# A decoder layer in one fused kernel: feed-forward orders changed, weighted values turned in two parts, q/k and v copied from two banks, residuals of four pairs added on TensorE

## Chip, cores and metric

One core of a Trainium2 chip runs the whole kernel in one launch. The metric is the device time of one execution in microseconds (us); shown are several runs and their median. Lower is better.

## What is computed

```
x = layernorm(x + attention(x))               # L=4, batch 256, E=256, 16 heads of 16, causal over the 4 positions
x = layernorm(x + ssm(ctx, z=x))              # 4 sequences of 256 steps, 256 channels, 16 states
x = layernorm(x + ffn(x))                     # weights and activations rounded to integers

attention: qkv = x @ Wqkv.T; softmax(q.k/4) over earlier positions; sum of v; @ Wo.T
ssm:       state_n = state_n * exp(delta*A_n) + (delta*u)*B_n   (a scan over the 256 steps, for n in 0..15)
           y = sum_n state_n * C_n + D*u;  y = y * silu(z)
ffn:       xq = round(x / s), s = max|x|/127 + 1e-5 for each token; weights rounded to -1, 0, 1
           h = silu(xq@Wgate.T * s*wg) * (xq@Wup.T * s*wu);  h rounded the same way;  out = hq@Wdown.T * scales
```

## The kernel before

The 1024 tokens are eight tiles of 128 (t = 0..7), two tiles for each of the four positions or sequences (a pair, p or l = 0..3). All orders are written out by hand: each engine has its own program in `build`, and the engines meet at semaphores only. A wait stands in an engine's queue, so everything behind it on that engine waits too.

**The scan loop.** The state-space part is 32 units: state n = i % 16 of half c = i // 16 (sequences 0 and 1, then 2 and 3). A unit i goes through all engines:

- TensorE, `b_row(i)` (L297): one row of B spread over 128 partitions into `p_r`, the first bank of `p_g`. It waits for `s_dbu`, that is for `inject(i-1)`.
- VectorE, `inject(i)` (L1096): times `du`, into two banks of `p_b`; then `scan(i)` (L1104). The program in step i is `inject(i+1)`, `scan(i)`, and then whatever else VectorE has in that step.
- ScalarE, `decays(i)` (L629): two exponentials, at most two units ahead of the scan.
- GpSimd, `times_c(i)` (L913): the state times a row of C that a DMA brought, into `cs`.
- TensorE, `sum_state(i)` (L315): adds `cs` to `p_y` by a matmul with the identity. In step j TensorE does `b_row(j+1)`, `sum_state(j-3)` and then an extra piece of other work.

**What is threaded into the loop.** Everything else goes into chosen steps of these five programs: the q/k/v products of six tiles (`qkv_tile`, L250, steps 0 to 3, into `p_y` across its two banks, one copy of 768 columns by `qkv_out`, L567), those of tiles 6 and 7 (`query_key`, `value`, steps 13 to 16), scores and softmax, the weighted values, which `turn_o(l)` (L335) turns and adds up over positions with plain matmuls against the identity, `out_proj(l)` (L344), the turning of y (`turn_y`, L352, in transpose mode), residuals, layer norms and the rounding of the weights. All of these pass through one bank, `p_x`, the second bank of `p_g`, one after the other. Residual 1 (`residual1`, L1134: x1 = x_sb + p_x) and residual 2 (`residual2`, L1142: x2 = x1 + turned y) are VectorE's. For pair 2 of the first norm and pairs 0 and 1 of the second, and pair 3 of the first, ScalarE computes the statistics afterwards: `stats` (L669 to L675) copies each tile of a pair with a running sum (`s_tsum`), then squares it around the mean (`s_ssq`); GpSimd's `root_act` makes the factors and ScalarE's `standardise1`/`standardise2` (L660, L685) apply them. In step 14 ScalarE does `standardise1(0)`, `standardise1(1)` before `query_key_out(6)`.

**After the loop.** Eight feed-forward tiles go through a pipeline of all engines. TensorE: `gate_mm(t)` (L369, into `p_g`), `up_mm(t)` (L376, into the first half of `p_b`), `turn(t)` (L475), `down(t)` (L491). ScalarE: `gates(t)` (L805, silu), `scaled(t)` (L814), `turned(t)` (L822). VectorE: `products(t)` (L1247, gate times up), `largest(t)` (L1252), `quantised(t, r)` (three small scale operations, with the residual and the sums of tile r between them). GpSimd: `out_scale(t)` (L1021), `ints(t)` (L1017). `gates(t)` waits for `products(t-2)`, `up_mm(t)` for `products(t-1)`, and `products(t)` for `scaled(t-2)`, whose input lies where it writes. At the start of this part the last two pairs are still on their way: `gated(1)` (L1155) makes y of the second half, for which ScalarE's `z_gates(1)` and the last `sum_state` are needed; y is turned, `residual2(2)`, `residual2(3)` and `moments2` follow on VectorE, `root(3, ...)` and `root(4, ...)` (L927 to L930) on GpSimd, and then `standardise2`, the tokens' scales (L1162 to L1169), `rounded` (L705), `x_ints` (L956), `turn_x` (L361) and `x_out` (L710), before tiles 4 to 7 can start.

ScalarE's order there, before:

```
z_gates(1); gates(0); gates(1); scaled(0); gates(2); turned(0); gates(3)
standardise2(2); standardise2(3); rounded(2); rounded(3); scaled(1); x_out(1); turned(1)
gates(4); scaled(2); turned(2); scaled(3)
for t in 5..8: gates(t) if t < 8; scaled(t-1); turned(t-2)
```

## Time and profile before

| | us |
|---|---|
| median of 3 runs | 211.54 |
| lowest, highest | 209.97, 213.77 |
| the profiled execution | 211.47 |
| its span, first to last instruction | 209.8 |

| engine | busy us | share of the span |
|---|---|---|
| TensorE (PE) | 158.2 | 75% |
| VectorE (DVE) | 177.1 | 84% |
| ScalarE (ACT) | 149.5 | 71% |
| GpSimd (POOL) | 135.7 | 65% |

How to read it: the profile is one execution. Times in its rows are in us from the span's start. PEld is TensorE's loading of the stationary operand, which overlaps PE. A float32 matmul appears as two records. A bracket such as [1.07 <-PE p_g L297] says that the engine was idle for 1.07 us before this instruction and that the last thing it waited for was what PE did at line 297. "PEclk" is the granted clock of TensorE, 1.00 being 2.4 GHz and 0.50 being 1.2 GHz. About 1.7 us of the execution lie outside the span.

### The profile page before, as it was taken

To read this page: it belongs to the slowest core of one execution; us is meant where nothing else is said; L and a number is where in the kernel's file an instruction comes from. 1 tells how busy PE (TensorE), PEld (TensorE's weight loads), DVE (VectorE), ACT (ScalarE), POOL (GpSimd) and SP (SyncE) were. 2 spreads that over 40 slices of the span, in tenths; PEclk is the share of its full clock that TensorE was granted. 3 is DMA by queue.
4 is the path that set the end of the run, shared out by engine and by line. 5 is a ranking of instruction groups with operands and counts; after the bars stand their busy time and mean duration, and the time that the engine had idled before them with its cause. 6 is when DMAs were issued, how large, how long until landed. Compare 5 with 4: busy or idle time off the path is not lost.

```text
span 209.8 us, 2036 instructions
## 1 busy us (share of the span) xinstructions
PE 158.2 (75%) x600; PEld 81.9 (39%) x600; DVE 177.1 (84%) x208; ACT 149.5 (71%) x224; POOL 135.7 (65%) x130
## 2 busy tenths in 40 slices
PE   8867788999998496988976665797869823949670
PEld 7312344443365143445531221773424411626350
DVE  1598898979999999897999999769976948769984
ACT  6698986378999236999994867438875356768760
POOL 7000089557799788979999899916990154039943
PEclk9999999999999969999997999699999995799998
DMA  5999351222222111221111212121000000000112
GB/s 141 352 432 417 87 167 62 55 100 50 73 79 55 50 50 52 69 84 50 50 50 50 93 57 50 70 84 49 2 0 2 0 0 0 3 0 25 50 41 84
DMA packets 7977, 16.70 MB, mean 80 GB/s; under 512 B 1016, under 2 KB 2304, under 8 KB 7456
## 3 DMA queue, kind: packets, MB, share of 16 engines
q1 hardware_dynamic: 7968, 16.59, 23.4%
q8 instruction: 4, 0.07, 0.1%
q14 instruction: 5, 0.04, 0.1%
HBM read 15.47 MB, written 1.11 MB: 79 GB/s over the span
## 4 chain that ended last, share of the span: by engine, by line
DVE 33%; PE 22%; ACT 20%; issue 12%; POOL 12%; POOLq 0%; DVEq 0%; ACTq 0%
DVE state L1104 13%; POOL cs L913 6%; PE p_y L315 5%; DVE p_b L1096 5%; ACT decay L629 4%; PE p_y L250 4%; ACT wraw L650 3%; PE p_g L335 3%; DVE cs L1247 2%; DVE hmax L1252 2%; DVE delta L1072 2%; PE p_b L239 2%; PE p_g L344 2%; ACT x L660 2%; ACT qkv L567 2%
## 5 line engine op out<-in xcount | busy, mean ns | idle before, releaser
L913 POOL TENSOR_TENSOR cs<-state,c_ring 128x1024 f32<-128x1024 f32 (+1 forms) x32 | 74.7, 2338 | 39.9 <-DMA c_ring<-bc_dram 22.0
L1104 DVE TENSOR_TENSOR_SCAN state<-decay,p_b 128x1024 f32<-128x1024 f32 x32 | 72.8, 2279 | 0.6 <-ACT decay L629 0.5
L315 PE MATMUL p_y<-cs,ident 128*128 128x512 f32 x128 | 62.3, 612 | 0.2 <-ACT qkv L567 0.2
L1096 DVE TENSOR_TENSOR p_b<-du,p_g 128x1024 f32<-128x1024 f32 x32 | 39.1, 1223 | 10.4 <-PE p_g L297 9.7
L629 ACT ACTIVATE decay<-delta,a_neg 128x510 f32<-128x510 f32 x64 | 42.4, 711 | 4.0 <-DVE state L1104 3.9
L315 PEld LDWEIGHTS p_y<-cs,ident 128*128 128x128 f32 x128 | 24.6, 194 | 20.7 <-issue 18.0
L297 PE MATMUL p_g<-bc,sel 96*128 96x512 bf16 x32 | 12.3, 385 | 13.6 <-DVE p_b L1096 12.6
L376 PE MATMUL p_b<-wq,qkv 128*128 128x512 bf16 x32 | 9.1, 410 | 7.6 <-DVE cs L1247 7.6
L1017 POOL TENSOR_SCALAR wraw<-state 128x1024 bf16<-128x1024 f32 x7 | 7.3, 1043 | 10.5 <-ACT state L814 10.5
L1247 DVE TENSOR_TENSOR cs<-u,p_b 128x1024 f32<-128x1024 f32 x8 | 9.8, 1220 | 5.1 <-ACT u L805 3.1
L805 ACT ACTIVATE u<-p_g,gscale 128x1024 f32<-128x1024 f32 x8 | 8.9, 1109 | 5.7 <-PE p_g L369 5.7
L297 PEld LDWEIGHTS p_g<-bc,sel 96*128 96x128 bf16 x32 | 3.1, 97 | 25.1 <-DVE p_b L1096 21.9
L335 PE MATMUL p_g<-ident,prod 128*128 128x128 f32 x72 | 10.4, 311 | 3.2 <-POOL prod L896 2.3
L250 PE MATMUL p_y<-wqkv_sb,xt_sb 128*128 128x512 f32 (+1 forms) x32 | 11.3, 495 | 1.9 <-ACT qkv L567 1.9
L335 PEld LDWEIGHTS p_g<-ident,prod 128*128 128x128 f32 x72 | 9.9, 223 | 5.7 <-issue 3.1
L814 ACT ACTIVATE state<-cs,magic,hr 128x1024 f32<-128x1024 f32 (+1 forms) x9 | 10.2, 1139 | 2.6 <-DVE hr L1266 2.5
L890 POOL TENSOR_TENSOR prod<-qkv 128x1024 f32<-128x1024 f32 (+1 forms) x5 | 10.7, 2148 | 0.0
L369 PE MATMUL p_g<-wq,qkv 128*128 128x512 bf16 x32 | 8.3, 382 | 3.0 <-ACT u L805 2.4
L250 PE MATMUL p_g<-wqkv_sb,xt_sb 128*128 128x512 f32 (+1 forms) x20 | 8.7, 561 | 2.1 <-ACT qkv L571 2.1
L660 ACT ACTIVATE x<-x,nmr,rstd 128x256 f32<-128x256 f32 x8 | 4.3, 591 | 8.3 <-POOL nmr L938 5.2
L1252 DVE TENSOR_REDUCE hmax<-cs 128x1 f32<-128x1024 f32 x8 | 9.7, 1216 | 0.2
L896 POOL TENSOR_TENSOR prod<-qkv,sc 128x1024 f32<-128x1024 f32 (+1 forms) x5 | 8.8, 1758 | 0.2
(176 smaller groups left out, 278.6 us busy)
## 6 DMA issues: line engine op xcount, KB each, us to landing
c_ring<-bc_dram SPq DMA_DIRECT2D x32, 256.0 KB, 3.0
xt_sb<-xt SPq DMA_DIRECT2D x2, 512.0 KB, 6.9
x_sb<-x SPq DMA_DIRECT2D x1, 1024.0 KB, 8.4
wraw<-wgate SPq DMA_DIRECT2D x1, 1024.0 KB, 10.4
wraw<-wup SPq DMA_DIRECT2D x1, 1024.0 KB, 12.2
wraw<-wdown SPq DMA_DIRECT2D x1, 1024.0 KB, 14.0
out<-decay SPq DMA_DIRECT2D x8, 128.0 KB, 1.9
wqkv_sb<-wqkv SPq DMA_DIRECT2D x1, 768.0 KB, 6.2
```

What stands on the lines that cost most here:

```text
L250: mm = pe.matmul(dst, xt_sb[:, e, t * P:(t + 1) * P], wqkv_sb[:, e, lo:hi], start=(e == 0), stop=(e == 1))
L297: pe.matmul(p_r, sel[:, i % DS, :], bc3[:, cols(i // DS)], start=True, stop=True).then_inc(s_brep, 1)
L315: mm = pe.matmul(p_y[:, cols(h)], ident[:], cs[:, i % CSLOTS, cols(h)], start=(n == 0), stop=(n == DS - 1))
L335: mm = pe.matmul(p_x[:, e * 2 * P + tt * P:e * 2 * P + (tt + 1) * P], prod[:, VSLOT[l] + m, tt * E + e * P:tt * E + (e + 1) * P], ident[:] ...
L629: ins = act.activation(decay[:, k, h, :, 1:S], delta[:, h, cols(c)].rearrange("p (b s) -> p b s", b=2)[:, :, 1:S], ACT.Exp, scale=a_neg[:, ...
L814: act.activation(qf[k][:, part], hid[k][:, part], ACT.Identity, scale=hr[:, k:k + 1], bias=magic[:]).then_inc(s_qf, 1)
L890: pool.tensor_tensor(prod[:, slot:slot + n, :].rearrange("p m (h e) -> p m h e", h=2), qs[:, m:m + n, :, E:2 * E], qs[:, l:l + 1, :, 0:E]. ...
L913: pool.tensor_tensor(cs[:, k, 0:n * BANK].rearrange("p (h t) -> p h t", h=n), state[:, b, 0:n * BANK].rearrange("p (h t) -> p h t", h=n), ...
L1096: dve.tensor_tensor(inj(i).rearrange("p (h t) -> p h t", h=HALF), du[:, :, cols(i // DS)], p_r.unsqueeze(1).to_broadcast([P, HALF, BANK]), ...
L1104: dve.tensor_tensor_scan(state[:, i % STATES, :], decay[:, i % 2].rearrange("p h b s -> p (h b s)"), inj(i), 0.0, ALU.mult, ALU.add).then_ ...
L1247: dve.tensor_tensor(hid[k], gate[:, k, :], p_b[:, 0:2 * BANK], ALU.mult).then_inc(s_hid, 1)
L1252: link(dve.tensor_reduce(hmax[:, k:k + 1], hid[k], AX.X, ALU.max, apply_absolute_value=True))
```

## The change

1. **q/k and v in two banks.** `qkv_tile` signals after the q/k columns (bank 0 of `p_y`) and after the v columns (bank 1); ScalarE copies them one after the other, and the next tile's q/k product waits only for the copy of q/k.
2. **Weighted values in two parts.** `turn_o(2)` and `turn_o(3)` are done one token tile at a time, in two steps of the loop; `out_proj(2)` and `out_proj(3)` go one step later.
3. **Residuals on TensorE.** For pairs 2 and 3 of the first residual `out_proj` adds x by a matmul with the identity; for pairs 0 and 1 of the second `turn_y_add` replaces the transposes by plain matmuls and adds x1 in the same way. ScalarE's `stats` then copies from `p_x` into x1 or x2 with the sum, where it copied x1 or x2 into a scrap tile; TensorE waits for that copy (`s_tsum`) where it waited for the residual. VectorE's four residuals are gone.
4. **Orders.** In step 14 `query_key_out(6)` comes ahead of the two `standardise1`; `weight_out(1)` moves from step 20 to 23. After the loop ScalarE does `gates(0)` first and `z_gates(1)` behind it, `gates(3)` behind `scaled(1)`, and the orders of tiles 4 to 6 change on TensorE and ScalarE. GpSimd computes the two `root` ahead of `out_scale(1)`.

```diff
             def qkv_tile(t):
-                qkv_piece(t, p_y[:, 0:BANK], 0, BANK)
+                if t > 2:
+                    pe.wait_ge(s_qk_sb, t - 2)
+                qkv_piece(t, p_y[:, 0:BANK], 0, BANK).then_inc(s_qk_mm, 1)
+                if t > 2:
+                    pe.wait_ge(s_qkv_sb, t)
                 qkv_piece(t, p_y[:, BANK:3 * E], BANK, 3 * E).then_inc(s_qkv, 1)
...
-            def turn_o(l):
+            def turn_o(l, tiles=(0, 1)):
                 pe.wait_ge(s_pv, l)
-                for tt in range(2):
+                for tt in tiles:
...
+                    if l >= 2:
+                        mm = pe.matmul(p_x[:, tt * E:(tt + 1) * E], ident[:], x_sb[:, 2 * l + tt, :], start=False, stop=True)
                 mm.then_inc(s_oproj, 1)
...
+            def turn_y_add(p):
+                for tt in range(2):
+                    for h in range(HALF):
+                        pe.matmul(p_x[:, tt * E + h * P:tt * E + (h + 1) * P], y[:, h, p * S + tt * P:p * S + (tt + 1) * P],
+                                  ident[:], start=True, stop=False)
+                        mm = pe.matmul(p_x[:, tt * E + h * P:tt * E + (h + 1) * P], ident[:],
+                                       x1[:, 2 * p + tt, h * P:(h + 1) * P], start=False, stop=True)
                 mm.then_inc(s_yt, 1)
...
                 if j == 17:
                     pe.wait_ge(s_qkp_sb, 4)
-                    turn_o(2)
+                    turn_o(2, (0,))
                 if j == 18:
+                    turn_o(2, (1,))
+                if j == 19:
                     out_proj(2)
                 if j == 20:
                     pe.wait_ge(s_yz, 1)
-                    pe.wait_ge(s_res1, 3)
-                    turn_y(0, p_x)
+                    pe.wait_ge(s_tsum, 2)
+                    turn_y_add(0)
...
                 if j == 26:
-                    pe.wait_ge(s_x2, 2)
-                    turn_o(3)
+                    pe.wait_ge(s_tsum, 6)
+                    turn_o(3, (0,))
                 if j == 27:
+                    turn_o(3, (1,))
+                if j == 28:
                     out_proj(3)
...
             down(0)
+            for p in (2, 3):
+                turn_x(p, p_t[:, (p - 2) * E:(p - 1) * E])
             pe.wait_ge(s_hid, 3)
             up_mm(3)
-            for p in (2, 3):
-                turn_x(p, p_t[:, (p - 2) * E:(p - 1) * E])
-            pe.wait_ge(s_x2, 4)
+            pe.wait_ge(s_x2, 2)
             turn(1)
...
             def qkv_out(t):
+                act.wait_ge(s_qk_mm, t - 1)
+                act.activation(qkv[:, t, 0:BANK], p_y[:, 0:BANK], ACT.Copy).then_inc(s_qk_sb, 1)
                 act.wait_ge(s_qkv, t + 1)
-                act.activation(qkv[:, t, :], p_y[:, 0:3 * E], ACT.Copy).then_inc(s_qkv_sb, 1)
+                act.activation(qkv[:, t, BANK:3 * E], p_y[:, BANK:3 * E], ACT.Copy).then_inc(s_qkv_sb, 1)
...
             def stats(a, p, n):
 
+                for t in range(2 * p, 2 * p + 2):
+                    act.activation(a[:, t, :], p_x[:, (t % 2) * E:(t % 2 + 1) * E], ACT.Copy,
+                                   accum_out=tsum[:, t:t + 1]).then_inc(s_tsum, 1)
+                act.wait_ge(s_tsum, 2 * n)
                 if n > 1:
                     act.wait_ge(s_ssq, 2 * (n - 1))
...
+            gates(0)
+            standardise1(3)
             z_gates(1)
-            gates(0)
             gates(1)
             scaled(0)
             gates(2)
             turned(0)
-            gates(3)
...
             scaled(1)
+            gates(3)
...
                 if t < NT:
-                    out_scale(t)
                     if t == 1:
                         root(3, 4, 2, nmr2, s_nmr)
                         root(4, 6, 2, nmr2, s_nmr)
+                    out_scale(t)
```

The order of TensorE's rows in steps 17 to 21 of the loop before (rows of weighted values are L335, of the output projection L344, of turned y L352; each `b_row` is L297):

```order
L335 MATMUL p_g<-ident,prod 128x128 x12
L297 MATMUL p_g<-bc,sel 128x512
L315 MATMUL p_y<-cs,ident 128x512 x2
L344 MATMUL p_g<-wo_sb,xt_sb 128x256 x4
L297 MATMUL p_g<-bc,sel 128x512
L315 MATMUL p_y<-cs,ident 128x512 x2
L297 MATMUL p_g<-bc,sel 128x512
L315 MATMUL p_y<-cs,ident 128x512 x2
L352 MATMUL p_g<-ident,y 128x128 x4
```

and the same place in the changed kernel, where the lines are L341, L351 and L355, L368 and L370, and each `b_row` is L302:

```order
L341 MATMUL p_g<-ident,prod 128x128 x6
L302 MATMUL p_g<-bc,sel 128x512
L321 MATMUL p_y<-cs,ident 128x512 x2
L341 MATMUL p_g<-ident,prod 128x128 x6
L302 MATMUL p_g<-bc,sel 128x512
L321 MATMUL p_y<-cs,ident 128x512 x2
L351 MATMUL p_g<-wo_sb,xt_sb 128x256 x2
L355 MATMUL p_g<-x_sb,ident 128x256
L351 MATMUL p_g<-wo_sb,xt_sb 128x256 x2
L355 MATMUL p_g<-x_sb,ident 128x256
L302 MATMUL p_g<-bc,sel 128x512
L321 MATMUL p_y<-cs,ident 128x512 x2
```

The twelve matmuls of the weighted values are now six and six with a `b_row` between them, the projection is one step later, and two matmuls with the identity have come into it.

ScalarE right after the loop, before (L710 is `x_out(0)`, L660 `standardise1(3)`, L680 `z_gates(1)`, L805 the gates):

```order
L710 ACTIVATE qkv<-p_g 128x4x256
L660 ACTIVATE x<-x,nmr,rstd 128x256 x2
L680 ACT_TABLE_LOAD
L680 ACTIVATE sz<-x 128x1024
L805 ACTIVATE u<-p_g,gscale 128x1024 x2
L814 ACTIVATE state<-cs,magic,hr 128x1024
```

and in the changed kernel (L738, L687, L708 and L832 are the same four):

```order
L738 ACTIVATE qkv<-p_g 128x4x256
L832 ACT_TABLE_LOAD
L832 ACTIVATE u<-p_g,gscale 128x1024
L687 ACTIVATE x<-x,nmr,rstd 128x256 x2
L708 ACTIVATE sz<-x 128x1024
L832 ACTIVATE u<-p_g,gscale 128x1024
L841 ACTIVATE state<-cs,magic,hr 128x1024
```

The first gate now stands ahead of the normalisation of pair 3 and of its silu; the table load stands ahead of that gate.

## Rows read from the trace of the kernel before

**Rows 1.** The page: busy time, the chain that ended last, the scan's group.
```profile
PE 158.2 (75%) x600; PEld 81.9 (39%) x600; DVE 177.1 (84%) x208; ACT 149.5 (71%) x224; POOL 135.7 (65%) x130
...
DVE 33%; PE 22%; ACT 20%; issue 12%; POOL 12%; POOLq 0%; DVEq 0%; ACTq 0%
...
L1104 DVE TENSOR_TENSOR_SCAN state<-decay,p_b 128x1024 f32<-128x1024 f32 x32 | 72.8, 2279 | 0.6 <-ACT decay L629 0.5
```

**Rows 2.** Windows: stretch, length, busy PE, PEld, DVE, ACT, POOL; PEclk, DMA.
```profile
24.00:40.00 16.00, 13.25 (x40) 6.61 (x40) 14.23 (x9) 11.98 (x16) 10.20 (x5) 1.00 0.41 116
...
99.00:132.50 33.50, 22.79 (x60) 9.64 (x60) 33.04 (x26) 26.41 (x59) 31.95 (x22) 0.95 0.18 60
...
176.00:200.00 24.00, 17.63 (x129) 10.77 (x130) 20.14 (x43) 16.80 (x17) 13.96 (x24) 0.90 0.05 17
```

**Rows 3.** Timeline, `qkv_tile(4)` on TensorE: start, us, engine, operation, idle before.
```profile
29.47 2.85 PE L250 MATMUL p_y<-wqkv_sb,xt_sb 128*128 128x512 f32 x8 [0.68 <-ACT qkv L567]
```

**Rows 4.** Groups by line and shape, ScalarE: copies of 768, 512 and 256 columns.
```profile
L567 ACT ACTIVATE qkv<-p_y 128x768 f32<-128x768 f32 x4 | 3.2, 804 | 2.6 <-PE p_y L250 2.6
...
L571 ACT ACTIVATE qkv<-p_g 128x512 f32<-128x512 f32 x2 | 1.1, 574 | 0.0
...
L575 ACT ACTIVATE qkv<-p_g 128x256 f32<-128x256 f32 x2 | 0.7, 374 | 0.0
```

**Rows 5.** Timeline, steps 14 and 15, and GpSimd in step 22.
```profile
80.47 2.07 ACT L660 ACTIVATE x<-x,nmr,rstd 128x256 f32<-128x256 f32 x4 [3.03 <-POOL nmr L930]
...
84.52 1.23 DVE L1096 TENSOR_TENSOR p_b<-du,p_g 128x1024 f32<-128x1024 f32 x1 [1.07 <-PE p_g L297]
...
119.53 2.37 POOL L913 TENSOR_TENSOR cs<-state,c_ring 128x1024 f32<-128x1024 f32 x1 [0.81 <-DVE state L1104]
```

**Rows 6.** Timeline, steps 18 to 20: projection, a residual, turned y.
```profile
99.32 1.99 PE L344 MATMUL p_g<-wo_sb,xt_sb 128*128 128x256 f32 x8 [0.79 <-ACT xt_sb L641]
...
104.91 0.66 DVE L1134 TENSOR_TENSOR x<-x_sb,p_g 128x512 f32<-128x512 f32 x1
...
105.71 0.63 PE L352 MATMUL p_g<-ident,y 128*128 128x128 f32 x4 [0.35 <-DVE x L1134]
```

**Rows 7.** Timeline, weighted values turned: pair 1, pair 3, and what waited.
```profile
61.41 2.05 PE L335 MATMUL p_g<-ident,prod 128*128 128x128 f32 x16 [0.51 <-DVE x L1134]
...
132.65 5.44 PE L335 MATMUL p_g<-ident,prod 128*128 128x128 f32 x32 [2.31 <-POOL prod L896]
...
138.34 1.23 DVE L1096 TENSOR_TENSOR p_b<-du,p_g 128x1024 f32<-128x1024 f32 x1 [3.54 <-PE p_g L297]
```

**Rows 8.** Timeline, the end of the loop: first gate product, first gate, `gated(1)`.
```profile
151.70 1.02 PE L369 MATMUL p_g<-wq,qkv 128*128 128x512 bf16 x4 [0.18 <-issue]
...
156.59 1.10 ACT L805 ACTIVATE u<-p_g,gscale 128x1024 f32<-128x1024 f32 x1
...
162.25 1.23 DVE L1155 TENSOR_TENSOR y<-p_y,sz 128x1024 f32<-128x1024 f32 x1 [1.36 <-PE p_y L315]
```

**Rows 9.** Timeline, moments, `out_scale(1)`, `standardise2(2)`, `products(2)`.
```profile
166.59 0.15 DVE L1130 BATCH_NORM_AGGREGATE mv<-bn 128x2 f32<-128x6 f32 x1
...
169.10 0.19 POOL L1021 TENSOR_TENSOR oscale<-hs,wscale 128x1 f32<-128x1 f32 x1 [5.80 <-DVE hs L1256]
...
170.79 1.09 ACT L685 ACTIVATE x_sb<-x_sb,nmr,rstd 128x256 f32<-128x256 f32 x2 [1.72 <-POOL nmr L930]
...
175.33 1.22 DVE L1247 TENSOR_TENSOR cs<-u,p_b 128x1024 f32<-128x1024 f32 x1
```

**Rows 10.** Timeline, `scaled(2)` and the products of tiles 4, 6 and 7.
```profile
182.79 1.23 ACT L814 ACTIVATE state<-cs,magic,hr 128x1024 f32<-128x1024 f32 x1
...
184.05 1.22 DVE L1247 TENSOR_TENSOR cs<-u,p_b 128x1024 f32<-128x1024 f32 x1 [1.74 <-ACT state L814]
...
192.90 1.22 DVE L1247 TENSOR_TENSOR cs<-u,p_b 128x1024 f32<-128x1024 f32 x1
...
196.56 1.22 DVE L1247 TENSOR_TENSOR cs<-u,p_b 128x1024 f32<-128x1024 f32 x1
```

More of the change, by code:

```diff
@@ L337, in turn_o @@
                                            start=(m == 0), stop=(m == l))
-                mm.then_inc(s_ot, 1)
+                if tiles[-1] == 1:
+                    mm.then_inc(s_ot, 1)
             def out_proj(l):
@@ L451, in _ @@
                     pe.wait_ge(s_yz, 1)
-                    pe.wait_ge(s_res1, 3)
-                    turn_y(0, p_x)
+                    pe.wait_ge(s_tsum, 2)
+                    turn_y_add(0)
                 if j == 21:
-                    pe.wait_ge(s_x2, 1)
-                    turn_y(1, p_x)
+                    pe.wait_ge(s_tsum, 4)
+                    turn_y_add(1)
                 if j == 23:
@@ L536, in _ @@
             down(1)
+            pe.wait_ge(s_gate, 5)
+            gate_mm(5)
             turn(2)
-            for t in range(5, NT):
+            pe.wait_ge(s_hid, 5)
+            up_mm(5)
+            down(2)
+            turn(3)
+            for t in range(6, NT):
                 gate_up(t)
+                down(t - 3)
                 turn(t - 2)
-                down(t - 3)
             turn(NT - 2)
@@ L766, in _ @@
                     weight_round(i - 16)
-                if i == 18:
+                if i == 19:
                     o_out(2)
-                if i in (19, 20, 25):
-                    weight_out((19, 20, 25).index(i))
+                if i in (19, 23, 25):
+                    weight_out((19, 23, 25).index(i))
+                if i == 20:
+                    act.wait_ge(s_oproj, 3)
+                    stats(x1, 2, 1)
                 if i == 21:
-                    act.wait_ge(s_res1, 3)
-                    stats(x1, 2, 1)
+                    act.wait_ge(s_yt, 1)
+                    stats(x2, 0, 2)
                 if i == 22:
-                    act.wait_ge(s_x2, 1)
-                    stats(x2, 0, 2)
+                    act.wait_ge(s_yt, 2)
+                    stats(x2, 1, 3)
                     standardise1(2)
                 if i == 23:
-                    act.wait_ge(s_x2, 2)
-                    stats(x2, 1, 3)
                     probs(3)
@@ L787, in _ @@
                     ffn_scales(0, 4)
[L788 removed]
+                if i == 28:
                     o_out(3)
[L790 removed]
                     rounded(0)
                     rounded(1)
[L793 to L794 removed]
+                if i == 29:
+                    act.wait_ge(s_oproj, 4)
                     stats(x1, 3, 4)
@@ L797, in _ @@
                     x_out(0, p_x)
-                    standardise1(3)
             def gates(t):
@@ L847, in _ @@
             scaled(2)
+            scaled(3)
+            gates(5)
             turned(2)
-            scaled(3)
-            for t in range(5, NT + 1):
+            scaled(4)
+            turned(3)
+            for t in range(6, NT + 1):
                 if t < NT:
```

39 lines of the change are left out of this document (14 added, 25 removed).

## The prediction

> **What bounds the kernel now.** I read the page first, then windows by stage, then the chain of waits in order of time, then the timeline around each place that the change touches. No engine is full over the span: VectorE is busy for 84% and holds 33% of the chain that ended last, the other engines 12 to 22% each [rows 1]. So the end is set by handoffs, stage by stage:
>
> - Steps 0 to 4 of the loop: TensorE. `qkv_tile(4)` waited 0.68 us for the copy of the tile before [rows 3], and VectorE's next `inject` stood behind it.
> - Steps 14 to 31: VectorE and GpSimd together. From 99 to 132.5 us VectorE was busy for 33.04 of 33.5 us and GpSimd for 31.95 [rows 2]. A step costs VectorE 1.23 + 2.28 = 3.5 us at the least [rows 1, 5]. A gain on one of the two alone is therefore worth little here, and that is my main caution.
> - Step 26: `turn_o(3)` held TensorE for 5.44 us, `b_row(28)` stood behind it, VectorE idled for 3.54 us [rows 7].
> - After the loop: a chain through all engines, with VectorE busy for 20.14 of 24 us from 176 on [rows 2].
>
> **The change, part by part.** The sum is made against the profiled execution (211.47 us: a span of 209.8 and 1.7 outside), which is the median of the runs shown (211.54) to 0.1.
>
> *1. q/k and v in two banks.* The f32 product of 512 columns appears as records 0.43 us apart, of 256 columns 0.21 apart: four of each make the 2.85 us of `qkv_tile` [rows 3]. The q/k copy now runs beside the v product and the v copy beside the next tile's q/k product. What can go is the idle time of about 0.68 us ahead of tiles 3, 4 and 5 and a little ahead of the first `sum_state`, 2.3 us in all. What is added is ScalarE's: two copies take 0.574 + 0.374 = 0.95 us, one takes 0.80 [rows 4], so 0.14 us a tile, 0.6 for four, which is the other end if all of it shows: -0.6. ScalarE is busy for 11.98 of 16 us there [rows 2], with two decays, a table load and a silu between these copies, so the q/k copy will often be late, not the product. I take about half of the ceiling, 1.2. The shift lasts: what follows is a chain of handoffs with no transfer at a fixed time in it.
>
> *2. The middle of the loop.* Four edits, taken together since VectorE and GpSimd both have to gain.
> - Step 14: the q/k copy stood behind `standardise1`, which had kept ScalarE idle for 3.03 us and then ran from 80.47 to 82.5, and VectorE idled 1.07 us for a row of B that stood behind the v product on TensorE, which needs that copy [rows 5]. The copy now falls into ScalarE's idle time. VectorE's 1.07 goes, but ScalarE, which feeds GpSimd's clips in steps 15 to 17, gains its 0.5 only. 0.5 passes on.
> - Three residuals of 0.66 us [rows 6] leave VectorE in steps 19 to 21: 2.0 us. Against this TensorE gets more. `out_proj` has 8 records in 1.99 us [rows 6]; two identity matmuls of 256 columns are 4 more records, 0.85. `turn_y` was 4 transposes in 0.63 us [rows 6]; `turn_y_add` is 8 plain matmuls of 128 columns, as in `turn_o(1)`, 16 records in 2.05 us [rows 7]: 1.4 more. TensorE's step is then b_row 0.2 + sum 1.7 + 2.0 = 4.0, or 4.6 with `out_proj`, against VectorE's 3.5 and its own extra work. VectorE has scores of over 1 us in steps 20 and 21, which cover the turned y; in step 19 it has only the two basic operations, and I expect 1.4 us of idle time behind `out_proj(2)`. VectorE still comes out ahead, but GpSimd can only give its one idle piece, 0.81 us [rows 5]. 0.8 passes on. `turn_o(3)` so starts 0.5 + 0.8 = 1.3 us earlier, its weighted values being GpSimd's.
> - `turn_o(3)`: 32 records took 5.44 us where 16 took 2.05, so some 1.3 us were lost after 2.31 us of idling on TensorE [rows 7]. A half is 16 records: 2.05 + 1.3 = 3.4 us if the loss comes again. `inject(28)` gains 5.4 - 3.4 = 2.0 and the 1.3 of before, 3.2 with a little lost. Then TensorE is the later one twice: the other half makes a step of 2.05 + 1.7 + 0.4 = 4.2, 0.6 over VectorE's 3.5; `out_proj(3)` with its residual, 2.6 + 1.7 + 0.4 = 4.7, costs 1.1. The fourth residual leaves VectorE, 0.7, and an old small wait goes, 0.2.
> - Sum: 3.2 - 0.6 - 1.1 + 0.7 + 0.2 = 2.4 us by the end of the loop.
>
> Bounds: if all of TensorE's added 2 x 0.85 + 2 x 1.4 = 4.5 us shows on VectorE, against 2.6 of residuals and a turning that brings 0.6, it is -1.3. If all of the 3.54 and 1.07 and the four residuals come, it is 3.5 + 1.1 + 2.6 = 7.2, which GpSimd excludes; with its limit the end is about 4.
>
> The Trainium skill bears on this edit: its page "Perfetto Trace Analysis" ("Transposes") says to use a transpose for a logical transposition and not a standard matmul, and "TensorE: Matmul & The Clock Gate" ("Terms") calls the transpose mode 4 times faster for float32. By that, eight plain products in place of two sets of four transposes would be 4 x 0.63 = 2.5 us a pair for turning alone. The trace has a plain f32 turn at 2.05 / 8 = 0.26 us against 0.16 for a transpose, 1.6 times, and I go by the trace; by the rule the result would be a rival, below.
>
> *3. `gates(0)` ahead of `z_gates(1)`.* The first gate product began at 151.70, the gate only at 156.59, behind a normalisation, a table load and a silu that waited for GpSimd's factors; `gate_mm(1)` and both last `sum_state` stood behind it on TensorE, and `gated(1)` began at 162.25 after waiting for them [rows 8]. Now TensorE can go through from 151.70: three groups of four bf16 matmuls (0.86 each by the spacing in 1.02) and three `sum_state` of 1.72 are 7.7, with the last landing 7.9: 159.6. That is 2.6 earlier. The silu for `gated(1)` needs the gate 1.1, normalisation and silu about 1.1 each after a table load, so it is ready some 2 us ahead. I take 2.4. Bounds: 0 (the last `cs` of GpSimd is late instead) and 3.
>
> *4. `root` ahead of `out_scale(1)`.* The moments of pair 2 were ready at 166.74, `out_scale(1)` held the queue until 169.10, `standardise2(2)` began at 170.79 [rows 9]. `root` can start 2.36 us earlier, GpSimd being idle for 5.80 us there [rows 9]. Standardising would end at 171.88 - 2.4 = 169.5, about when VectorE is through with tile 1, so the whole 2.4 reaches `products(2)`. Bounds 0 and 2.4.
>
> *5. Order of tiles 2 to 7.* From `products(2)` to `products(7)` it was 196.56 - 175.33 = 21.2 us [rows 9, 10]; with each step at the last one's 3.66 [rows 10] it is 18.3. Ceiling 2.9. The losses were in tiles 4 and 5: `products(4)` waited 1.74 us for `scaled(2)`, which ScalarE began at 182.79 behind `gates(4)` [rows 10]. In the new order `turn_x` comes ahead of `up_mm(3)`, so `x_out(1)` and `gate_mm(4)` come sooner; but `scaled(2)` still stands behind `gates(4)` and now `turned(1)`, and I leave 0.5 for it: 2.4. Floor 0.
>
> Everything else is free: `weight_out(1)` in step 23 is needed after the loop only.
>
> Sum: 1.2 + 2.4 + 2.4 + 2.4 + 2.4 = 10.8. 211.5 - 10.8 = **200.7 us**. All five act one after the other in time, so they add.
>
> **Rivals.**
> - *A. TensorE binds the middle.* Its added 4.5 us all show, part 2 is -1.3 and not 2.4: 204.4 us. For it: both idle pieces named above are TensorE's. Against: VectorE's scores cover half. 0.15.
> - *B. The tail has another late one.* `products(2)` finds the token scales or `up_mm(3)` late, so part 4 gives 1.2 and part 5 nothing: 204.3 us. For it: five engines, two accounted for by hand. 0.14. A and B together: 208.0 us, 0.10.
> - *C. Plain turning costs four times a transpose.* 2.5 - 1.0 = 1.5 us more for each of two pairs, 203.7 us, the reading of the rule cited above. 0.07.
> - *D. Slower: ScalarE holds `p_x`.* In steps 20, 21, 26 and 30 TensorE now waits for ScalarE's copy, and the next `b_row` is behind that wait; VectorE used to clear `p_x` in 0.66 us. If ScalarE, busy for 26.41 of 33.5 us [rows 2], comes to each copy a whole step (3.5 us) late, it is 4 x 3.5 = 14 us: 214.7. It decides from a mean wait of 10.8 / 4 = 2.7 us on. Against: in these steps ScalarE is one or two units ahead, and its copy replaces a copy that it made anyway. 0.06.
>
> **How the numbers follow.** Forecast 0.48, A 0.15, B 0.14, A and B 0.10, C 0.07, D 0.06. About 2% (4.2 us, below 207.3) is what can be told from no change. Faster by more: 0.48 + 0.15 + 0.14 + 0.07 = 0.84; within: 0.10; slower: 0.06. For the range, the high ends of parts 3 and 5 and of part 2 would take off up to 2.7 more, so 198; upwards it goes past A and B to 206.5 and leaves out part of their joint case and D.
>
> **What would show it.** Right: VectorE's wait ahead of `inject(28)` at 1.5 to 2 us and not 3.5; a new wait of 1 to 1.5 us behind `out_proj(2)` and `out_proj(3)`; the first gate right after the first gate product; `root` right after the moments, with `products(2)` following `quantised(1)`; product steps of 3.3 to 4.2 us. The first gate product begins some 3.6 us earlier (151.7 to 148.1), `gated(1)` at about 156.3, `products(7)` at about 185.8. Wrong: TensorE waiting for ScalarE at the turned y (D), eight-matmul turns of over 3 us (C), or the first gate product beginning no earlier than 151.7.

## The result, and the profile after

| | before | after |
|---|---|---|
| median, us | 211.3 (4 runs, 209.97 to 213.77) | 199.94 (4 runs, 198.74 to 203.28) |
| after / before | | 0.945, 95% interval 0.940 to 0.950 |
| span of the profiled execution | 209.8 | 201.6 |
| granted clock of TensorE, mean | 0.945 | 0.940 |

The change brings 11.4 us by the medians; 10.8 were forecast. The same code, run twice more beside the kernel before, brought 10.0 and 11.0 us (`all_parts` and `all_parts_2` below). Medians, here and below, are of all executions, and the ratios with their intervals leave out those more than 1.5% above the fastest of their kernel. The profiled execution of the changed kernel is its slowest of four (203.28 us; the others have spans of 196.9 to 198.6), and what makes it long turned out to be the most useful finding, so I read it beside a second profile of the same code, `all_parts` (198.88 us, span 197.1).

The page of the changed kernel, busy time and the chain that ended last (for [rows 1]):

```profile
PE 164.2 (81%) x632; PEld 88.9 (44%) x632; DVE 175.2 (87%) x204; ACT 149.4 (74%) x228; POOL 135.8 (67%) x130
...
PE 28%; DVE 24%; POOL 24%; issue 11%; ACT 10%; POOLq 0%; DVEq 0%; ACTq 0%
```

No engine does less work worth speaking of: VectorE is 1.9 us less busy, TensorE 6.0 more. Most of the gain is idle time, and the chain passes from VectorE (33% to 24%) to TensorE and GpSimd.

Windows of the changed kernel (columns as in [rows 2]): the start of the loop, the middle, two stretches of 4 us at half clock, and the tiles:

```profile
24.00:40.00 16.00, 14.64 (x44) 7.29 (x44) 15.20 (x10) 12.27 (x20) 11.81 (x6) 1.00 0.37 116
98.00:131.00 33.00, 24.51 (x90) 13.80 (x91) 31.16 (x23) 27.33 (x60) 32.27 (x22) 0.98 0.22 64
130.00:134.00 4.00, 3.58 (x17) 3.54 (x18) 1.93 (x1) 2.25 (x4) 4.00 (x3) 0.50 0.18 59
168.00:172.00 4.00, 3.31 (x18) 1.94 (x19) 3.49 (x8) 3.58 (x5) 1.88 (x4) 0.50 0.00 0
172.00:196.00 24.00, 19.27 (x141) 12.05 (x138) 21.56 (x49) 18.28 (x19) 14.19 (x25) 0.89 0.08 27
```

In the middle GpSimd is now the full one (busy for 32.27 of 33 us), and VectorE is idle for 1.84 us where it was for 0.46 of 33.5.

Timeline of the changed kernel, the loop (start, us, engine, line, operation, idle before). First the q/k copy and the v copy, and a `qkv_tile` (for [rows 3, 4]):

```profile
28.01 0.58 ACT L592 ACTIVATE qkv<-p_y 128x512 f32<-128x512 f32 x1
...
28.49 0.38 ACT L594 ACTIVATE qkv<-p_y 128x256 f32<-128x256 f32 x1
...
28.73 2.82 PE L251 MATMUL p_y<-wqkv_sb,xt_sb 128*128 128x512 f32 x8 [0.15 <-ACT qkv L592]
...
79.20 0.60 ACT L598 ACTIVATE qkv<-p_g 128x512 f32<-128x512 f32 x1 [3.34 <-PE p_g L251]
...
103.79 1.23 DVE L1130 TENSOR_TENSOR p_b<-du,p_g 128x1024 f32<-128x1024 f32 x1 [1.56 <-PE p_g L302]
...
105.31 0.38 PE L368 MATMUL p_g<-ident,y 128*128 128x128 f32 x2
...
107.09 0.38 PE L302 MATMUL p_g<-bc,sel 96*128 96x512 bf16 x1
...
130.42 3.75 PE L341 MATMUL p_g<-ident,prod 128*128 128x128 f32 x16 [2.95 <-POOL prod L927]
...
134.64 1.23 DVE L1130 TENSOR_TENSOR p_b<-du,p_g 128x1024 f32<-128x1024 f32 x1 [2.71 <-PE p_g L302]
...
139.35 1.23 DVE L1130 TENSOR_TENSOR p_b<-du,p_g 128x1024 f32<-128x1024 f32 x1 [1.22 <-PE p_g L302]
...
143.88 1.23 DVE L1130 TENSOR_TENSOR p_b<-du,p_g 128x1024 f32<-128x1024 f32 x1 [1.11 <-PE p_g L302]
```

The wait of a q/k product fell from 0.68 to 0.15 us. The whole of `turn_y_add(0)`, eight matmuls, runs from 105.31 to the next `b_row` at 107.09: 1.8 us, forecast 2.0. The new waits behind `out_proj(2)` (1.56) and `out_proj(3)` (1.11) are there. But half of the weighted values of pair 3, 16 records, took 3.75 us, and `inject(28)` still waited for 2.71, against 3.54 in [rows 7].

And after the loop (for [rows 8 to 10]):

```profile
149.59 1.28 ACT L832 ACT_TABLE_LOAD   x1
149.67 1.02 PE L387 MATMUL p_g<-wq,qkv 128*128 128x512 bf16 x4
...
150.88 1.11 ACT L832 ACTIVATE u<-p_g,gscale 128x1024 f32<-128x1024 f32 x1
...
157.60 1.23 DVE L1188 TENSOR_TENSOR y<-p_y,sz 128x1024 f32<-128x1024 f32 x1 [0.56 <-PE p_y L321]
...
158.98 1.06 PE L361 MATMUL p_b<-ident,y 128*128 128x128 f32 x8 [0.55 <-DVE y L1188]
...
162.18 0.19 POOL L958 TENSOR_TENSOR vv<-mv,eps 128x2 f32<-128x2 f32 x1 [2.72 <-DVE mv L1164]
...
168.08 0.61 PE L379 MATMUL p_b<-ident_bf,qkv 128*128 128x128 bf16 x4 [3.70 <-POOL qkv L987]
...
168.29 1.22 DVE L1274 TENSOR_TENSOR cs<-u,p_b 128x1024 f32<-128x1024 f32 x1
...
171.71 1.22 DVE L1274 TENSOR_TENSOR cs<-u,p_b 128x1024 f32<-128x1024 f32 x1 [0.31 <-PE p_b L394]
...
172.26 1.90 PE L387 MATMUL p_g<-wq,qkv 128*128 128x512 bf16 x4
...
176.56 1.22 DVE L1274 TENSOR_TENSOR cs<-u,p_b 128x1024 f32<-128x1024 f32 x1 [1.13 <-ACT state L841]
...
187.95 1.21 DVE L1274 TENSOR_TENSOR cs<-u,p_b 128x1024 f32<-128x1024 f32 x1
```

The first gate comes right after the first gate product (its table load ran beside the product), `root` 0.23 us after the moments' last part began (161.95), and `products(2)` directly behind the token scales. The gate product of tile 4 (172.26) took 1.90 us, where 1.02 is its time at full clock; that comes back below.

Starts of the same instructions in two profiles cut the span into stretches that add up, so that a gain can be put where it arises. `warm` is the last experiment's kernel, `warm_both_no_step14`.

| stretch, us | before | after | `all_parts` | `warm` |
|---|---|---|---|---|
| start to `inject(0)` | 19.93 | 19.94 | 19.49 | 18.94 |
| to `inject(6)` (part 1) | 22.71 | 21.11 | 21.13 | 21.12 |
| to `inject(12)` | 24.12 | 24.12 | 24.12 | 24.12 |
| to GpSimd's first clip of weights (step 14) | 25.43 | 25.64 | 25.20 | 25.45 |
| to the end of pair 3's weighted values on GpSimd (residuals) | 40.30 | 39.46 | 39.43 | 39.48 |
| to the end of the last scan (halves) | 22.54 | 22.73 | 19.79 | 19.72 |
| to `gated(1)` (part 3) | 7.22 | 4.60 | 4.61 | 4.61 |
| to `products(2)` (part 4) | 13.08 | 10.69 | 10.67 | 10.68 |
| to `products(7)` (part 5) | 21.23 | 19.66 | 19.22 | 18.08 |
| to the end of the span | 13.24 | 13.65 | 13.44 | 13.40 |
| sum | 209.8 | 201.6 | 197.1 | 195.6 |

The 0.4 us that `all_parts` has less up to `inject(0)` lie ahead of everything that the change touches.

### The profile page after: what moved, and what is told of

Its sections match the earlier page's. It is cut to its first block, busy times and chain, and to the rows that moved or that the text cites. A ratio compares the mean times of both kernels' runs of the same rounds, so it can differ in the third digit from the quotient of the medians.

```text
span 201.6 us, 2102 instructions
## 1 busy us (share of the span) xinstructions
PE 164.2 (81%) x632; PEld 88.9 (44%) x632; DVE 175.2 (87%) x204; ACT 149.4 (74%) x228; POOL 135.8 (67%) x130
## 3 DMA queue, kind: packets, MB, share of 16 engines
HBM read 15.47 MB, written 1.11 MB: 82 GB/s over the span
## 4 chain that ended last, share of the span: by engine, by line
PE 28%; DVE 24%; POOL 24%; issue 11%; ACT 10%; POOLq 0%; DVEq 0%; ACTq 0%
POOL cs L944 12%; PE p_y L321 10%; DVE state L1138 7%; DVE cs L1274 3%; POOL prod L927 3%; POOL wraw L951 3%; PE p_g L341 3%; ACT decay L656 3%; DVE p_b L1130 2%; DVE hmax L1279 2%; POOL prod L921 2%; DVE delta L1106 2%; PE p_b L240 2%; PE p_g L387 2%; PE p_y L251 1%
## 5 line engine op out<-in xcount | busy, mean ns | idle before, releaser
L321 PEld LDWEIGHTS p_y<-cs,ident 128*128 128x128 f32 x128 | 25.3, 199 | 22.7 <-issue 18.4
L302 PE MATMUL p_g<-bc,sel 96*128 96x512 bf16 x32 | 12.8, 398 | 9.4 <-DVE p_b L1130 8.4
L341 PE MATMUL p_g<-ident,prod 128*128 128x128 f32 x72 | 10.9, 312 | 3.9 <-POOL prod L927 2.9
L341 PEld LDWEIGHTS p_g<-ident,prod 128*128 128x128 f32 x72 | 10.2, 222 | 7.3 <-issue 4.7
L832 ACT ACTIVATE u<-p_g,gscale 128x1024 f32<-128x1024 f32 x8 | 8.9, 1106 | 3.6 <-PE p_g L387 3.4
L302 PEld LDWEIGHTS p_g<-bc,sel 96*128 96x128 bf16 x32 | 3.2, 99 | 18.8 <-DVE p_b L1130 15.4
L510 PE MATMUL p_y<-wq,wraw 128*128 128x256 bf16 x64 | 9.2, 294 | 0.6 <-ACT wraw L849 0.4
L387 PE MATMUL p_g<-wq,qkv 128*128 128x512 bf16 x32 | 9.1, 411 | 0.0
## 6 DMA issues: line engine op xcount, KB each, us to landing
wraw<-wdown SPq DMA_DIRECT2D x1, 1024.0 KB, 14.2
```

Source lines behind the costliest of these rows:

```text
L302: pe.matmul(p_r, sel[:, i % DS, :], bc3[:, cols(i // DS)], start=True, stop=True).then_inc(s_brep, 1)
L321: mm = pe.matmul(p_y[:, cols(h)], ident[:], cs[:, i % CSLOTS, cols(h)], start=(n == 0), stop=(n == DS - 1))
L341: mm = pe.matmul(p_x[:, e * 2 * P + tt * P:e * 2 * P + (tt + 1) * P], prod[:, VSLOT[l] + m, tt * E + e * P:tt * E + (e + 1) * P], ident[:] ...
```

## The experiments

The kernels named `no_` are the changed one with one part undone (in `no_halves_no_adds` two), and the two named `warm_` have something added. Each ran 6 times, beside 11 of the kernel before on the same chip: the first four on one chip, the next four on a second, the last four on a third. No run of all parts stood beside the second four, so their medians are compared with those of all parts across chips. Theory at the outset: the five parts add, with the sizes forecast, except that the halves hang on TensorE's clock. Rivals: the sizes are others and cancel, or the gain is all after the loop.

| kernel | median | lowest to highest | ratio to before, 95% |
|---|---|---|---|
| `all_parts` | 201.80 | 198.88 to 204.63 | 0.943 to 0.959 |
| `no_banks` | 203.34 | 201.80 to 205.66 | 0.952 to 0.965 |
| `no_halves` | 202.68 | 201.43 to 203.81 | 0.953 to 0.964 |
| `no_halves_no_adds` | 202.11 | 200.99 to 203.04 | 0.951 to 0.961 |
| `no_step14` | 201.30 | 199.38 to 204.72 | 0.944 to 0.954 |
| `no_gate_first` | 202.12 | 201.36 to 204.55 | 0.951 to 0.960 |
| `no_root_first` | 201.95 | 200.65 to 204.03 | 0.949 to 0.957 |
| `no_tile_order` | 200.65 | 199.71 to 202.40 | 0.946 to 0.955 |
| `all_parts_2` | 200.93 | 199.21 to 203.20 | 0.941 to 0.955 |
| `no_tile_order_2` | 202.39 | 200.62 to 204.54 | 0.949 to 0.963 |
| `warm_values` | 199.48 | 197.96 to 201.58 | 0.938 to 0.951 |
| `warm_both_no_step14` | 199.33 | 197.29 to 200.54 | 0.935 to 0.949 |

The intervals of most neighbours overlap: the medians alone rank the parts badly, because executions of one kernel differ by 2 to 6 us. The stretches of the profiles do it better, since a stretch in which the clock doesn't change repeats to about 0.1 us (`inject(6)` to `inject(12)`: 24.11 to 24.13 in all 14 profiles). The others have to be compared with an eye on the granted clock. Even the stretch of part 1 is touched: in `no_gate_first` and both `no_tile_order`, where part 1 is untouched, it is 22.0 to 22.3 us and not 21.1, and TensorE's clock was 0.50 from 20 to 24 us.

**All parts**, the changed kernel itself.

> The changed kernel again, as the reference of all the others and for a second profile. The first profiled execution of it (203.3 us) was 3 us above the other three (198.7 to 200.3), and in it the middle of the loop (edits 2 and 3 and step 14 together) brought only 0.4 us of the 2.4 forecast. Theory 'sum': a median of 199 to 200.5, and in a faster execution the middle brings 2 us or more. Theory 'TensorE in the middle': the middle brings under 1 us in this profile too.

The weighted values and `inject(28)`, `inject(29)` in its timeline:

```profile
129.52 2.02 PE L341 MATMUL p_g<-ident,prod 128*128 128x128 f32 x16 [2.92 <-POOL prod L927]
...
131.79 1.23 DVE L1130 TENSOR_TENSOR p_b<-du,p_g 128x1024 f32<-128x1024 f32 x1 [0.74 <-PE p_g L302]
...
135.51 1.23 DVE L1130 TENSOR_TENSOR p_b<-du,p_g 128x1024 f32<-128x1024 f32 x1 [0.23 <-PE p_g L302]
```

and its window there, all at full clock:

```profile
130.00:134.00 4.00, 4.00 (x26) 3.00 (x26) 3.26 (x3) 1.37 (x3) 4.00 (x2) 1.00 0.20 65
```

The same 16 records behind the same wait (2.92 and 2.95 us) took 2.02 us here and 3.75 in the profile above. By the end of the loop that is 2.9 us, in the same code.

**Part 1 undone.**

```diff
-                qkv_piece(t, p_y[:, 0:BANK], 0, BANK).then_inc(s_qk_mm, 1)
+                qkv_piece(t, p_y[:, 0:BANK], 0, BANK)
...
-                act.activation(qkv[:, t, BANK:3 * E], p_y[:, BANK:3 * E], ACT.Copy).then_inc(s_qkv_sb, 1)
+                act.activation(qkv[:, t, :], p_y[:, 0:3 * E], ACT.Copy).then_inc(s_qkv_sb, 1)
```

> The changed kernel with one copy of 768 columns again (edit 1 undone). Sum: 1.2 us slower than all_parts by the forecast, 1.6 by the two traces (inject(6) at 42.64 before and 41.05 after). Rival 'swallowed': the shift is taken up by GpSimd's full stretch later, under 0.5 us slower.

```profile
29.59 2.85 PE L250 MATMUL p_y<-wqkv_sb,xt_sb 128*128 128x512 f32 x8 [0.68 <-ACT qkv L589]
```

The 0.68 is back, three times, and `inject(0)` to `inject(6)` is 23.21 us against 21.13 in `all_parts`: 2.1 us, both with a clock of 0.66 to 0.68 from 20 to 24 us. Between the kernel before and the result, both at full clock there, it is 1.6. The part is worth more than the 1.2 that I took.

**The halves undone, and the halves and the residuals.**

```diff
                 if j == 26:
                     pe.wait_ge(s_tsum, 6)
-                    turn_o(3, (0,))
+                    turn_o(3)
                 if j == 27:
-                    turn_o(3, (1,))
-                if j == 28:
                     out_proj(3)
```

> The changed kernel with the weighted values of pairs 2 and 3 turned in one piece and the projections one step earlier (edit 2 undone, residuals still on TensorE). Sum: 2 us slower than all_parts, with VectorE's wait ahead of inject(28) back above 3 us. Rival 'clock': since TensorE ran the first half at the lower clock anyway (0.50 from 130 to 134 us) and a second half follows, the two parts bring under 1 us.

> The changed kernel with edits 2 and 3 both undone: the loop's weighted values in one piece and the four residuals on VectorE, weight_out(1) in step 20. The difference to no_halves is what the residuals on TensorE bring. Sum: 1.9 + 0.5 = about 2 to 2.5 us slower than all_parts. Theory 'TensorE in the middle': within 0.7 us of all_parts, since what VectorE gives away TensorE takes.

With the halves undone the 5.44 us of [rows 7] are back to the hundredth, and so is VectorE's wait:

```profile
129.72 5.44 PE L341 MATMUL p_g<-ident,prod 128*128 128x128 f32 x32 [2.28 <-POOL prod L923]
...
135.41 1.23 DVE L1126 TENSOR_TENSOR p_b<-du,p_g 128x1024 f32<-128x1024 f32 x1 [3.51 <-PE p_g L302]
...
139.94 1.23 DVE L1126 TENSOR_TENSOR p_b<-du,p_g 128x1024 f32<-128x1024 f32 x1 [1.04 <-PE p_g L302]
```

The stretch to the last scan is 23.01 us. So the halves bring 3.2 us where the clock is full and 0.3 where it is half. There are cases between: in `no_banks` and `no_step14`, whose halves are as changed, the first half took 3.18 and 2.49 us and the stretch 21.4 and 21.5. (The last stretch of `no_halves` is 14.58 us and not 13.4 to 13.65. That isn't the halves: TensorE ran the last tile's 16 records in 3.62 us at half clock, against 1.96 in `all_parts`.) With the residuals back on VectorE too, GpSimd waits again for the scan:

```profile
117.41 2.36 POOL L927 TENSOR_TENSOR cs<-state,c_ring 128x1024 f32<-128x1024 f32 x1 [0.80 <-DVE state L1121]
```

and the stretch before is 40.28 us against 39.56 in `no_halves`: by the time GpSimd is through, the residuals on TensorE are worth 0.7 us, about GpSimd's idle piece. They give 0.5 back in the next stretch (23.01 against 22.52), where VectorE now waits 1.04 us for the row behind `out_proj(3)`; 0.2 are left by the end of the loop, and the medians (202.68 and 202.11) don't show even that. With the halves in, no kernel without the residuals was run, so what they bring there isn't shown.

**Step 14 undone.**

```diff
                 if i == 14:
-                    query_key_out(6)
                     standardise1(0)
                     standardise1(1)
+                    query_key_out(6)
```

> The changed kernel with standardise1(0) and (1) ahead of query_key_out(6) in step 14 again. Sum: 0.5 us slower than all_parts. Rival, from the profile of the changed kernel: the q/k product of tile 6 runs at the lower clock there and is ready only after the norm's factors (copy at 79.20 after 3.34 us of waiting, factors at 78.86), so the new order holds the normalisation back and undoing it is 0 to 0.4 us faster.

From `inject(12)` to the first clip it took 25.45 us, and with the new order 25.20 to 25.64 in nine profiles and 24.83 and 24.85 in two (`no_banks`, `no_halves`). In those two `inject(15)` came 13.3 us after `inject(12)`, as before and in this run, in the nine 13.8 to 14.2. TensorE comes back from two idle pieces (1.64 and 1.75 us) at half clock there, and the q/k product that the copy waits for ends sooner or later with how long that lasts; in the profile of the result ScalarE waited 3.34 us for it, so that `standardise1` began at 79.69 behind the copy where its factors were there earlier. So the order brings 0.6 us when the product is early. What it brings when the product is late isn't shown: all three profiles with the old order (before, this run, `warm_both_no_step14`) have the early one. The clock differed before the reordered instructions ran: the row of B behind the second idle piece, over 3 us ahead of them, took 0.39 us in those three and 0.61 in the other eleven. Why isn't settled.

**Part 3 undone.**

```diff
+                    standardise1(3)
...
-            gates(0)
-            standardise1(3)
             z_gates(1)
+            gates(0)
```

> The changed kernel with z_gates(1) and standardise1(3) ahead of gates(0) again (edit 4, first part undone). Sum: 2.4 us slower than all_parts. Rival: the last cs of GpSimd is the next late one, and it is under 1 us slower.

```profile
153.90 1.47 PE L387 MATMUL p_g<-wq,qkv 128*128 128x512 bf16 x4 [2.45 <-ACT u L833]
155.16 4.91 PE L321 MATMUL p_y<-cs,ident 128*128 128x512 f32 x8
...
160.10 1.23 DVE L1188 TENSOR_TENSOR y<-p_y,sz 128x1024 f32<-128x1024 f32 x1 [3.05 <-PE p_y L321]
```

`gated(1)` came 8.91 us after the last scan, not 4.60. The gate is late, TensorE idles for 2.45 us behind it, and then the two `sum_state` take 4.91 us instead of the 3.60 with all parts: the wait costs itself and then 1.3 us at the lower clock. Undoing the part costs 4.3 us; against the kernel before, which waited the same 2.44 us there and had no such fall, it brought 2.6.

**Part 4 undone.**

```diff
                 if t < NT:
+                    out_scale(t)
                     if t == 1:
                         root(3, 4, 2, nmr2, s_nmr)
                         root(4, 6, 2, nmr2, s_nmr)
-                    out_scale(t)
-                    if t == 1:
```

> The changed kernel with out_scale(1) ahead of the two root on GpSimd again. Sum: 2.4 us slower than all_parts. Rival B: products(2) finds something else late, and it is under 1.2 us slower.

```profile
164.20 0.19 POOL L1054 TENSOR_TENSOR oscale<-hs,wscale 128x1 f32<-128x1 f32 x1 [5.00 <-DVE hs L1282]
...
170.43 1.22 DVE L1273 TENSOR_TENSOR cs<-u,p_b 128x1024 f32<-128x1024 f32 x1
...
174.08 1.03 PE L387 MATMUL p_g<-wq,qkv 128*128 128x512 bf16 x4
...
177.52 1.22 DVE L1273 TENSOR_TENSOR cs<-u,p_b 128x1024 f32<-128x1024 f32 x1
```

`gated(1)` to `products(2)` is 13.08 us again, against 10.69: the 2.4 to the hundredth. But `products(4)` (177.52) now has no wait, where it waited 1.13 us for `scaled(2)` above, and `products(2)` to `products(7)` is 18.66, not 19.66. Part 4 is worth 1.4 by `products(7)` in these two profiles, and 0.95 by the end, where the last stretch is 13.2 and not 13.65. The medians, on different chips, differ by 0.2 (`all_parts`) and 1.0 (`all_parts_2`).

What is given back follows the clock. In all eleven profiles with the new order of tiles the stretch of the tiles goes with the time of the gate product of tile 4 (L387 at 172.26 in the result): 19.66 or 19.67 us where it took 1.90 or 1.91 (the result, `all_parts_2`, `no_halves`, `no_step14`), 19.40, 19.30, 19.22 and 19.16 where it took 1.62, 1.55, 1.47 and 1.40, 18.84 with 1.08 (`no_gate_first`), 18.66 with 1.03 (this run, 174.08) and 18.08 with 1.02 in the last experiment. In `no_gate_first` the two `root` are ahead of `out_scale(1)`, and the tiles are nearly as quick as here. So most of the 1.0 us is the moment at which full clock came back, and not a price of `root` being early; how much a later start of `products(2)` itself moves that moment isn't shown.

**Part 5 undone, twice.** On TensorE and ScalarE the order of tiles 2 to 7 as before.

```diff
-            for p in (2, 3):
-                turn_x(p, p_t[:, (p - 2) * E:(p - 1) * E])
             pe.wait_ge(s_hid, 3)
             up_mm(3)
+            for p in (2, 3):
+                turn_x(p, p_t[:, (p - 2) * E:(p - 1) * E])
```

> The changed kernel with the order of the feed-forward tiles on TensorE and ScalarE as before (turn_x behind up_mm(3), gates(3) ahead of standardise2(2), turn ahead of down). Sum: 2.4 us slower than all_parts, 1.6 by the two traces (products(2) to products(7) 21.2 us before and 19.7 after). Rival B: nothing of it reaches the end, within 0.5 us.

This is one of the edit's places; `gates(3)` and the orders of `turn`, `down`, `gates` and `scaled` of the later tiles went back too. The stretch was 21.16 us, 1.9 more than in `all_parts`, and the median 1.2 us less, on another chip. By the ratios to the kernel before beside each, the two are equal (0.950 and 0.951). That was against the theory, so both went once more, side by side.

> The changed kernel once more, beside the three that follow, because the differences seen inside single executions (2.4 us for the root, about 2 for the order of tiles, 2.6 to 4.3 for the gate) are larger than those between medians. Theory: executions of this code fall into two levels by the granted clock of TensorE at the turning of the weighted values of pair 3; from the end of GpSimd's products for that pair to the end of the loop it is either 19.8 us or 22.7 us, and the start up to inject(6) adds 40.0 to 42.8. So the median lies between 198.9 and 202 and the executions spread by 4 us or more. Rival (the spread is of this chip or hour): the executions agree within 1 us.

> The order of tiles 2 to 7 undone, all else as changed, a second time. The first time the profile had products(2) to products(7) 2.0 us longer and the median 1.2 us shorter than with all parts. Theory (the new order is worth its 2 us and the median was chance of the two levels): the stretch is again 21.2 us against 19.2 to 19.7, and the median is 1 to 2.5 us above all parts in this call. Rival (the order gives back elsewhere what it gains, for instance through the clock of TensorE): the median is again the same or lower than that of all parts, with the stretch again 21.2.

Again 21.16 us, and this time the median is 1.5 us above (202.39 against 200.93), though the intervals overlap (0.949 to 0.963 and 0.941 to 0.955). The stretches decide it, and the first comparison of medians is within what executions of one kernel differ by: the new order is worth 1.5 to 1.9 us in the tiles against the result and `all_parts`, of which 0.2 to 0.4 goes again in the last stretch (13.22 and 13.24 against 13.44 and 13.65). The old waits ahead of tiles 4 and 5 in the second run:

```profile
175.84 1.22 DVE L1265 TENSOR_TENSOR cs<-u,p_b 128x1024 f32<-128x1024 f32 x1 [1.66 <-ACT state L835]
...
180.94 1.22 DVE L1265 TENSOR_TENSOR cs<-u,p_b 128x1024 f32<-128x1024 f32 x1 [1.39 <-ACT u L826]
```

`all_parts_2` repeats the profile of the result: 16 records in 3.75 us, `inject(28)` waiting 2.69, span 201.5. The two levels that its expectation names are too few, though: `no_banks` and `no_step14` lie between them.

**Is it the clock?** TensorE gets something to do where it would wait:

```diff
                 if j == 26:
                     pe.wait_ge(s_tsum, 6)
+                    for k in range(8):
+                        pe.matmul(p_x[:, 0:P], ones[:], ones[:], start=True, stop=True)
                     turn_o(3, (0,))
```

> All parts, and eight float32 products of ones (128 columns) into p_x, whose result nobody reads, that TensorE does in step 26 ahead of its wait for the weighted values of pair 3. Theory (what the halves bring hangs on the clock that TensorE is granted when it comes back from idling there): the first half of the turned values then takes 2.0 to 2.6 us and not 3.75, inject(28) waits 0.8 us or less in the profile, the stretch from the end of GpSimd's products to the end of the loop is 19.8 us, and the median is 0.5 to 2 us below all parts, with fewer executions above 202. Rival (the added products delay b_row(27) or the turning itself, and cost what they bring): the stretch is 21 to 23 us and the median is the same or up to 1.5 us above all parts.

```profile
127.16 1.95 PE L479 MATMUL p_g<-ones 128*128 128x128 f32 x16
130.21 2.05 PE L341 MATMUL p_g<-ident,prod 128*128 128x128 f32 x16 [1.10 <-POOL prod L929]
...
132.51 1.23 DVE L1132 TENSOR_TENSOR p_b<-du,p_g 128x1024 f32<-128x1024 f32 x1 [0.73 <-PE p_g L302]
```

As expected: 2.05 us, a wait of 0.73, the stretch 19.73 us, the median 1.45 us below `all_parts_2` on the same chip, with intervals that overlap (0.938 to 0.951 and 0.941 to 0.955). One profile at 2.05 us could be luck, as four of the nine profiles with the halves and without added products have 2.02. But up to `inject(12)` this execution runs like those of the result, `all_parts_2` and `no_root_first`, to 0.02 us, and these three took 3.75 or 3.76. And with twelve more ahead of `turn_x(2)`, in `p_t`, and step 14 as before:

> All parts but the order of step 14, with the eight products of ones of the run before and twelve more (float32, 128 columns) into p_t ahead of turn_x(2), where TensorE was idle for 3.7 us and then granted half the clock from 168 to 172 us. Theory (the clock also costs the tiles 3 and 4): from 168 to 172 us the clock is above 0.9, the waits ahead of products(3) and products(4) (0.31 and 1.13 us) shrink, and products(2) to products(7) is 18.4 to 19.0 us and not 19.2 to 19.7; the median is 0.3 to 1 us below the run with the first eight alone. Rival (the twelve are themselves slow at half the clock and delay turn_x, and so x_out(1) and tile 4): the stretch is 19.7 us or more, and the median is the same or above the run with the first eight alone. Step 14 is worth nothing either way, as its own run showed.

```profile
164.00:168.00 4.00, 2.66 (x23) 1.36 (x24) 3.83 (x7) 3.99 (x5) 1.86 (x3) 1.00 0.00 0
168.00:172.00 4.00, 3.24 (x19) 1.58 (x17) 3.85 (x9) 3.75 (x4) 0.96 (x1) 1.00 0.00 0
```

Here too the weighted values took 2.05 us; `no_step14`, which runs alike up to `inject(12)`, took 2.49. From 164 to 172 us the clock is full, both waits are gone, and `products(2)` to `products(7)` is 18.08 us: more than expected on the spot (1.1 less than `all_parts`), less in the median (0.15 below `warm_values`, expected 0.3 to 1, with executions that spread by 3.3 us). It has the lowest median and the lowest single time (197.29) of all kernels here, 0.942 of before (0.935 to 0.949); that its median beats `warm_values` isn't shown, nor that of either against all parts, whose intervals overlap theirs.

## Why the prediction was right, step by step

The sum was 10.8; the profiles have 8.2 (the result) and 12.7 (`all_parts`, 0.4 of it from ahead of the change), the medians 11.4, 10.0 and 11.0. Every term was of the right sign or nothing, and none of the rivals came whole. That the sum met the first median to 0.6 us is partly luck: the errors cancel, and part 2 was a mean between cases that lie 3.5 us apart.

- *Part 1: 1.2.* It brought 1.6. My "about half of the ceiling" was too careful: the copies of q/k did come in time, the product waited 0.15 to 0.33 us.
- *Part 2: 2.4.* It brought 0.4 in the profile of the result (-0.2, 0.8 and -0.2) and 3.9 in `all_parts` (0.2, 0.9 and 2.75). GpSimd's 0.8 held. The 0.5 of step 14 didn't come in either: I had taken the q/k product to be there when the copy asked for it, and the copy now waits for a product that began at half clock. The step "2.05 + 1.3 = 3.4 us if the loss comes again" was the one with the right question and half an answer: the loss comes with the clock, whole (3.75 us), in part (3.18, 2.49) or not at all (2.02), and I wrote one value of that range as if it were the only one. `inject(29)` and `inject(30)`: forecast 0.6 and 1.1, found 1.22 and 1.11 at half clock, 0.23 and 1.11 at full.
- *Part 3: 2.4.* It brought 2.6. The table load that I had charged to the silu ran beside the gate product: it ended at 150.87, 0.2 us after the product.
- *Part 4: 2.4.* It brought 2.4 up to `products(2)`. "All five act one after the other in time, so they add" left out that the stretch of the tiles has no length of its own: it was 18.66 to 19.67 us in the same order, with the moment at which full clock came back, so undoing part 4 gave 1.0 back there. With both parts in, the two stretches together still brought 4.0 (the result) and 4.4 (`all_parts`) of the 4.8 forecast for parts 4 and 5.
- *Part 5: 2.4.* It brought 1.6 and 2.0. The 0.5 left for `scaled(2)` measured 1.13 and 0.70, and nothing where the gate product of tile 4 ran wholly at full clock (1.02 and 1.03 us).
- *Rival A* (TensorE binds the middle) came in size only: part 2 fell short by 2.0 of the 3.7 us that A takes from it, in the result's profile. The work added to TensorE cost 0.5 of the last stretch of the loop (`no_halves` against `no_halves_no_adds`); the rest follows the clock. *B*: waits of 1.4 us in tiles 3 and 4, but neither `products(2)` nor the whole of part 5.
- *C*: `turn_y_add`'s eight products took 1.8 us in all. The Trainium skill, page "TensorE: Matmul & The Clock Gate" ("Terms"), puts the transpose mode at 4 times faster for float32, by which the turning half alone would be 2.5 (an estimate). The trace disagrees with that 4 here, and with my 1.6 too, which set durations with their tail against each other. From start to start a plain product took 0.22 us (eight from 105.31 to 107.09) and a transpose 0.11 (eight of L361 from 158.98 to the next product at 159.88): 2.0 times.
- *D*: ScalarE waited for TensorE before its copies out of `p_x` (1.35 us behind `out_proj(2)`, 0.30 behind each turned y, 0.75 behind `out_proj(3)`), not the other way.
- *Places*: the first gate product was forecast at 148.1 and came at 149.67 and 145.83, `gated(1)` at 156.3 and came at 157.60 and 153.77, `products(7)` at 185.8 and came at 187.95 and 183.66. Each forecast lies between the two.

## What to carry to other kernels

When a block of TensorE work stands behind a wait like the ones here (2.3 to 3.7 us), price that block twice, at either level of the clock, and say that the result lies anywhere between the two; cheap products of something constant ahead of the wait took away the worse one in both profiles that had them. Judge parts of a change by stretches between the same instructions in two profiles, not by medians, when executions of one kernel spread by more than a part is worth; judge a part both by its own stretch and by the next ones; and before a difference in a stretch is put down to an edit, look whether the clock was the same in both. Where two engines share the bound, the gain is no more than the idle time of the fuller one, here 0.7 of 2.0 us of work taken off the other.
